# Masked attention without softmax on one core: the value projection as wide and narrow products, a bank a tile, and the last unit's second product in three pieces

## The chip, the cores and the metric

The kernel runs on one core of one Trainium2 chip. The metric is device microseconds (us) of the slowest, here the only, core; lower is better. Engine names below are those of the profile: PE is TensorE's matmul side and PEld its weight loads, DVE is VectorE, ACT is ScalarE, POOL is GpSimd, SP is SyncE, which issues most DMAs.

## What is computed

Inputs are x (8 batches, 1024 rows, 256 columns, float32), a symmetric 0/1 matrix adj (1024 x 1024) and three 256 x 256 weights.

```python
q = einsum('bnd,ed->bne', x, Wq); k = einsum('bnd,ed->bne', x, Wk); v = einsum('bnd,ed->bne', x, Wv)
rel = adj.T[None] * einsum('bnd,bmd->bnm', q, k)
rel = rel / norm(rel, axis=2, keepdims=True)
out = layernorm(x + einsum('bnm,bmd->bnd', rel, v), eps=1e-5)
```

## The kernel before, in words

**Units.** A batch is cut into two halves of 512 rows n; one half is a unit, so there are 16 units. Unit 0 and unit 1 are peeled (unit 1 is already the general form), units 2 to 13 are a loop of three trips with four units each, unit 14 is the general form again, and unit 15 (`LAST`) has code of its own. In all, 14 units run the general `unit` functions of the engines.

**Products.** PE multiplies in fp32r. Each float operand is kept as a rounded part `_hi` and a remainder `_lo`, and each product is three matmuls: hi with hi, hi with lo, lo with hi. Wq and Wk are folded into one matrix g at the start. Per unit PE does: two tiles y (g times x, 6 matmuls of 512 columns each); eight score tiles s0 to s7 (`scores`, 128 rows m by 512 columns n, 6 matmuls each) into a ring of four PSUM banks; eight steps rx0 to rx7 of the product of x with the masked scores (`rel_x`, 6 matmuls each), which add up in the two banks `zt[0]` and `zt[1]` (the two halves d of the depth 256); and four projections with Wv, `finish(p, n)`, one for each tile n of 128 rows. A projection has contraction over both depth halves d: for each d it multiplies zt_hi with wv_hi, zt_hi with wv_lo and zt_lo with wv_hi, six matmuls of 256 columns that add up in half of a bank `fin` (two tiles share a bank). The projections of unit u-1, called p, are done within unit u.

**The other engines.** For score tile j DVE multiplies by adj in place (`mask`), ACT rounds the result into rel_hi and then squares it, DVE takes the remainder rel_lo (`rel_split`, which waits for the square too and frees the ring bank), and POOL adds the square to a running sum (`add_square`). At the end of a unit DVE reduces and transposes that sum into `fin[1]` (`column_sums`), folds it twice (`move_sums`, `fold_sums`) and copies it into `normsq` (`spread_sums`, four copies); POOL raises it to the power -1/2 (`inverse_norm`). zt is split into zt_hi (ACT) and zt_lo (DVE). After a projection DVE computes x + fin * rnorm (`add_x`), takes mean and variance (`tile_stats`, `tile_aggr`), adds eps (`variance`); POOL takes the power -1/2 (`inverse_deviation`), DVE computes the shift (`shift_of`), ACT normalises four tiles in the unit after, and SP stores them.

**What sets the order.** Each engine's instructions run in the order written by hand in its functions `unit` and `last`, and semaphores tie the engines together. PE's order in `unit` (line 455) is s0, rx6 and rx7 of p between s1 and s2, y0, s3, rx0, finish 0 and 1, s4, rx1, finish 2 and 3, s5, rx2, y1, s6, rx3, s7, rx4, rx5. A tile may be written when the tile four places earlier in the ring has been split (`wait_bank`, line 321); `rel_x` of tile m waits for its `rel_split` (line 392); `finish` 0 waits for zt_lo, 2 for `spread_sums` (since column sums and projections 2 and 3 share `fin[1]`) and 0 and 2 for the additions of the unit before (lines 427 to 445). DVE's order is in lines 921 to 968 and, for the last unit, 970 to 1033.

**The last unit.** Unit 15 has no y to make. `last_rel_x(m, c)` (line 410) does the product for half c of the columns n at a time, with 256-column matmuls, so that the first half is ready for its split early; the order is written out in lines 481 to 510. Its four projections go to ring banks, and one of its four tiles (n = 1) is scaled on ACT and added on POOL (lines 661 to 664 and 765 to 768), since DVE adds the others. Stores of the four tiles are issued one by one, three by SP and one by ACT.

Of the kernel before, what the change touches and what calls it, by code (L numbers as in the profile page):

```python
# [13 lines left out]
P = 128  # L14
KT = D // P
# [68 lines left out]
def build(nc, x, xT, adj, wqk, wvT, out):  # L84
    ctx = ExitStack()
    with ctx:  # L86
# [91 lines left out]
        x_added = sem("x_added")  # L178
        stats_done = sem("stats_done")
# [5 lines left out]
        last_scaled = sem("last_scaled")  # L185
        last_added = sem("last_added")
# [23 lines left out]
        def fin_of(w, n):  # L210
# [4 lines left out]
        def zt_half(t, c):  # L215
            return t[:, :, c * D:(c + 1) * D]

        def zt_last(c):
            return zt[c][:, :].rearrange("p (d n) -> p d n", d=KT)

        colsum = fin[1][:, 0:COLS]
        scaled = sq[0][:, 0:D]
# [4 lines left out]
        def _(sp):  # L227
# [64 lines left out]
            for n in range(NT - 1):  # L292
                sp.wait_ge(normalised, LAST * NT + n + 1)
                sp.dma_start(unit_rows(out_rows, LAST)[:, n, :], xo[1][:, n, :]).then_inc(stored[1], 16)
# [4 lines left out]
        def _(pe):  # L299
# [110 lines left out]
            def last_rel_x(m, c):  # L410

                h = LAST % 2
                pe.wait_ge(lo_done, s_order(LAST, m) + 1)
                if m == 0:
                    pe.wait_ge(zt_lo_done, LAST * KT - 1 + c)
                n_ = slice(c * D, (c + 1) * D)
                rh, rl = rel_hi[h][:, m, n_], rel_lo[h][:, m, n_]
                for d in range(KT):
                    d_ = slice(d * P, (d + 1) * P)
                    o = zt[c][:, d * D:(d + 1) * D]  # L420
                    mm(o, xn_hi[:, m, d_], rh, m == 0 and d == 0, False, True)
                    mm(o, xn_hi[:, m, d_], rl, False, False, True)
                    last = mm(o, xn_lo[:, m, d_], rh, False, m == MT - 1, True)
                if m == MT - 1:
                    last.then_inc(z_full, 1)

            def finish(w, n):
# [27 lines left out]
            def unit(u, k):  # L455
# [21 lines left out]
                scores(u, k, 7)  # L477
# [3 lines left out]
            def last(u, k):  # L481
# [21 lines left out]
                for m in range(3, MT):  # L503
                    last_rel_x(m, 0)
                last_rel_x(3, 1)
                last_rel_x(4, 1)
                for m in range(5, MT):
                    last_rel_x(m, 1)
                for n in range(NT):
                    finish(u, n)  # L510
# [7 lines left out]
        def _(act):  # L518
# [65 lines left out]
            def split_zt_half(c):  # L584
                act.wait_ge(z_full, LAST * KT + (c + 1))
                to_hi(zt_half(zt_hi, c), zt_last(c)).then_inc(zt_hi_done, 1)
# [57 lines left out]
            def last(u, k):  # L644
# [11 lines left out]
                split_zt_half(0)  # L656
                for n in range(NT):
                    normalise(u - 1, (k - 1) % BODY, n)
                split_zt_half(1)

                act.wait_ge(fin_full, u * NT + 2)
                act.wait_ge(rnorm_done, u + 1)
                act.wait_ge(added, UNITS * ADDS)
                nc.scalar.activation(scaled, fin_of(u, 1), ACT.Copy, scale=rnorm[k % 2][:, 1:2]).then_inc(last_scaled, 1)
# [6 lines left out]
                act.wait_ge(last_normalised, 1)  # L671
                nc.scalar.dma_start(unit_rows(out_rows, u)[:, NT - 1, :], xo[1][:, NT - 1, :]).then_inc(stored[1], 16)
# [9 lines left out]
        def _(pool):  # L682
# [48 lines left out]
            def unit(u, k):  # L731
                odd = k % 2
                add_square(u, k, 1)
                if not odd:
# [18 lines left out]
                inverse_deviation(u - 1, (k - 1) % BODY, 0, NT, u)  # L753
                add_square(u, k, 7)

            def last(u, k):
                for j in (1, 2, 3):
                    add_square(u, k, j)
                inverse_norm(u - 1, (k - 1) % BODY)
                add_square(u, k, 4)  # L760
                inverse_deviation(u - 1, (k - 1) % BODY, 0, NT, u)
                for j in (5, 6, 7):
# [302 lines left out]
```

## Time and profile before

| what | value |
|---|---|
| median of 3 runs | 455.65 us (454.79 to 456.57) |
| the profiled execution's own time | 455.94 us |
| its span in the profile | 453.7 us |
| granted TensorE clock, mean | 0.997 of full |
| PE busy | 445.7 us, 98% of the span, 2184 matmuls |
| PEld, DVE, ACT, POOL busy | 83%, 66%, 53%, 56% |

The span is what the profiler sees between the first and the last instruction; 2.2 us of the execution's time lie around it. Busy shares of PE must be read with care: matmuls overlap, and each is listed longer than the distance to the next. So the time that a matmul costs is read from the starts of two that follow each other. A row of the timeline gives start, duration, engine, line, operation, output and inputs, shapes and count; what stands in brackets is how long the engine was idle before it and what ended the wait.

### The profile page before, as it was taken

Reading aid. Unit: us, or ns where it says so; the run is one execution under the profiler, and the core shown is the slowest. Engines: PE = TensorE matmul, PEld = TensorE weight load, DVE = VectorE, ACT = ScalarE, POOL = GpSimd, SP = SyncE. Lnnn points to the kernel's source line nnn. Section 1 sums busy time; section 2 is a strip of 40 time slices with the busy share of each in tenths; the row PEclk is TensorE's granted clock in tenths of the full one; section 3 lists DMA queues with packets and bytes.
Section 4 is the critical chain, followed back from the end, with each engine's and each line's share of the span. In section 5 each row is a group of like instructions: output and inputs, shape, how many; then the busy total and the mean of one; then the engine's idle time right before and its main releaser. Section 6 shows DMA issues by size and latency. Waiting matters only on the chain.

```text
span 453.7 us, 7324 instructions
## 1 busy us (share of the span) xinstructions
PE 445.7 (98%) x2184; PEld 378.3 (83%) x2184; DVE 298.0 (66%) x697; ACT 239.1 (53%) x451; POOL 256.3 (56%) x213
## 2 busy tenths in 40 slices
PE   8999999999999999999999999999999999999994
PEld 7888888888888888888888888888888888888994
DVE  3757757576575766757567575766747577575874
ACT  3755445465563745645465464654556455463643
POOL 2693557655475564756547465673647735564542
PEclk9999999999999999999999999999999999999998
DMA  6930103304042031411214121141302304020022
GB/s 235 405 112 12 48 1 107 127 1 139 4 152 78 33 107 46 139 46 46 92 46 139 46 94 45 46 139 46 132 7 92 122 17 139 1 70 25 0 94 93
DMA packets 11251, 37.72 MB, mean 83 GB/s; under 512 B 1248, under 2 KB 1760, under 8 KB 11232
## 3 DMA queue, kind: packets, MB, share of 16 engines
q1 hardware_dynamic: 11088, 37.36, 23.6%
q8 instruction: 9, 0.15, 0.1%
q10 hardware_dynamic: 144, 0.13, 0.1%
q14 instruction: 10, 0.08, 0.1%
HBM read 29.10 MB, written 8.39 MB: 83 GB/s over the span
## 4 chain that ended last, share of the span: by engine, by line
PE 98%; DMA 1%; DVE 0%; issue 0%; POOLq 0%; POOL 0%; ACT 0%
PE ring L302 49%; PE zt L302 39%; PE fin L302 10%; DMA wqk_sb<-wqk 1%; POOLq L86 0%; POOL rstd L693 0%; ACT xo L669 0%; DVE xo L870 0%; DVE stats L880 0%; DVE meanvar L886 0%; DVE var_eps L890 0%; DVE shift L902 0%
## 5 line engine op out<-in xcount | busy, mean ns | idle before, releaser
L701 POOL TENSOR_TENSOR sqsum<-sqsum,sq 128x512 f32<-128x512 f32 x112 | 145.6, 1300 | 163.1 <-ACT sq L574 162.8
L520 ACT ACTIVATE rel_hi<-ring 128x512 fp32r<-128x512 f32 x128 | 76.8, 600 | 192.4 <-DVE ring L807 192.2
L783 DVE TENSOR_TENSOR rel_lo<-ring,rel_hi 128x512 fp32r<-128x512 f32 x128 | 88.4, 690 | 104.4 <-ACT sq L574 96.0
L807 DVE TENSOR_TENSOR ring<-ring,adj_sb 128x512 f32<-128x512 f32 x128 | 88.2, 689 | 31.7 <-PE ring L302 29.9
L302 PE MATMUL zt<-rel_hi,xn_hi 128*128 128x512 f32 (+1 forms) x272 | 102.5, 377 | 0.0
L302 PE MATMUL zt<-rel_hi,xn_lo 128*128 128x512 f32 (+1 forms) x272 | 102.4, 376 | 0.0
L302 PE MATMUL zt<-rel_lo,xn_hi 128*128 128x512 f32 (+1 forms) x272 | 102.4, 376 | 0.0
L302 PE MATMUL ring<-y_hi,xt_hi 128*128 128x512 f32 x256 | 100.0, 391 | 0.0
L302 PE MATMUL ring<-y_lo,xt_hi 128*128 128x512 f32 x256 | 100.0, 390 | 0.0
L302 PE MATMUL ring<-y_hi,xt_lo 128*128 128x512 f32 x256 | 99.6, 389 | 0.0
L574 ACT ACTIVATE sq<-ring 128x512 f32<-128x512 f32 x112 | 66.4, 593 | 0.0
L302 PEld LDWEIGHTS zt<-rel_hi,xn_hi 128*128 128x128 f32 x272 | 51.2, 188 | 9.7
L302 PEld LDWEIGHTS zt<-rel_lo,xn_hi 128*128 128x128 f32 x272 | 51.2, 188 | 9.4
L302 PEld LDWEIGHTS zt<-rel_hi,xn_lo 128*128 128x128 f32 x272 | 51.2, 188 | 9.4
L302 PEld LDWEIGHTS ring<-y_hi,xt_lo 128*128 128x128 f32 x256 | 48.1, 188 | 10.2
L302 PEld LDWEIGHTS ring<-y_hi,xt_hi 128*128 128x128 f32 x256 | 48.2, 188 | 9.1
L302 PEld LDWEIGHTS ring<-y_lo,xt_hi 128*128 128x128 f32 x256 | 48.2, 188 | 8.8
L302 PE MATMUL fin<-wv_hl,zt_hi 128*128 128x256 f32 x240 | 44.3, 282 | 0.0
L302 PEld LDWEIGHTS fin<-wv_hl,zt_hi 128*128 128x128 f32 x240 | 39.2, 191 | 2.2
L716 POOL TENSOR_TENSOR xn_lo<-raw,xn_hi 128x512 fp32r<-128x512 f32 x28 | 36.3, 1295 | 0.0
L708 POOL TENSOR_TENSOR xt_lo<-raw,xt_hi 128x512 fp32r<-128x512 f32 x28 | 36.2, 1292 | 0.0
L302 PE MATMUL fin<-wv_hl,zt_lo 128*128 128x256 f32 x120 | 34.0, 283 | 0.0
(56 smaller groups left out, 469.3 us busy)
## 6 DMA issues: line engine op xcount, KB each, us to landing
xo<-x SPq DMA_DIRECT2D x16, 512.0 KB, 3.4
out<-xo SPq DMA_DIRECT2D x15, 512.0 KB, 2.6
raw<-xT SPq DMA_DIRECT2D x14, 512.0 KB, 3.9
raw<-x SPq DMA_DIRECT2D x14, 512.0 KB, 3.4
adj_sb<-adj SPq DMA_DIRECT2D x8, 512.0 KB, 8.4
raw<-xT SPq DMA_DIRECT2D x4, 256.0 KB, 5.4
wqk_sb<-wqk SPq DMA_DIRECT2D x2, 256.0 KB, 3.0
out<-xo SPq DMA_DIRECT2D x3, 128.0 KB, 1.9
```

The lines of the kernel that those rows point to most:

```text
L302: return nc.tensor.matmul(o, l, r, start=start, stop=stop, skip_group_check=shared)
L520: return nc.scalar.activation(dst, src, ACT.Copy)
L574: nc.scalar.activation(dst[:, :], ring[s_bank(u, k, j)][:, :], ACT.Square).then_inc(squared, 1)
L701: nc.gpsimd.tensor_tensor(sqsum[h][:, :], sqsum[h][:, :], sq[(ADDS * h + j - 1) % 2][:, :], ALU.add).then_inc(added, 1)
L708: nc.gpsimd.tensor_tensor(xt_piece(xt_lo[nb], i), raw_xt(i), xt_piece(xt_hi[nb], i).bitcast(F32), ALU.subtract).then_inc(xt_lo_done, 1)
L716: nc.gpsimd.tensor_tensor(xn_piece(xn_lo, i), raw_xn(u, i), xn_piece(xn_hi, i).bitcast(F32), ALU.subtract).then_inc(xn_lo_done, 1)
L783: return nc.vector.tensor_tensor(dst, src, hi.bitcast(F32), ALU.subtract)
L807: nc.vector.tensor_tensor(t, t, adj_sb[:, j, (k % 2) * HALF:(k % 2 + 1) * HALF], ALU.mult).then_inc(masked, 1)
```

## The change

The projection of tile n now has a whole bank, `fin[n % 2]`. For each depth half, zt_hi is multiplied by wv_hi and wv_lo side by side, one matmul of 512 columns, and zt_lo by wv_hi, one of 256 columns. The left half of the bank then holds the sum of hi with hi and lo with hi, the right half hi with lo, and DVE adds them to x in two instructions, `add_main` and `add_cross`. The projections move behind score tile 4: 0 and 1 straight after s4, 2 after rx2, 3 after rx3. Projection 1 waits for `spread_sums`, 2 and 3 for `add_cross` of the tile two before. The statistics of tile 3 and the variance move into the unit after, with POOL's `inverse_deviation`. In the last unit the product comes in three pieces (depth half 0 with all 512 columns; depth half 1 with columns 0 to 255; depth half 1 with columns 256 to 511), and DVE does all four additions.

```diff
-            return fin[n // 2][:, (n % 2) * D:(n % 2 + 1) * D]
+            return fin[n % 2][:, part * D:(part + 1) * D]
...
+        LAST_PIECES = ((0, 0, HALF), (1, 0, D), (1, D, HALF))
...
             def finish(w, n):
-                if at(w, LAST):
-                    pe.wait_ge(zt_lo_done, w * KT + (n // 2 + 1))
-                elif n == 0:
+                if n == 0:
                     pe.wait_ge(zt_lo_done, w * KT + KT)
...
-                if n % 2 == 0 and not (at(w, 0) or at(w, LAST)):
-                    pe.wait_ge(x_added, w * NT + (n + 2 - NT))
-                if n == 2 and not at(w, LAST):
+                if n == 1:
                     pe.wait_ge(normsq_done, w * QB + QB)
+                if n >= 2:
+                    pe.wait_ge(x_added, w * NT + (n - 1))
                 n_ = slice(n * P, (n + 1) * P)
-                o = fin_of(w, n)
+                w_ = [wv_hl[:, d, :, :].rearrange("p h e -> p (h e)") for d in range(KT)]
+                mm(fin[n % 2][:, :], zt_hi[:, 0, n_], w_[0], True, False)
                 for d in range(KT):
-                    mm(o, zt_hi[:, d, n_], wv_hl[:, d, 0, :], d == 0, False)
-                    mm(o, zt_hi[:, d, n_], wv_hl[:, d, 1, :], False, False)
-                    last = mm(o, zt_lo[:, d, n_], wv_hl[:, d, 0, :], False, d == KT - 1)
+                    mm(fin_of(w, n), zt_lo[:, d, n_], wv_hl[:, d, 0, :], False, False)
+                last = mm(fin[n % 2][:, :], zt_hi[:, 1, n_], w_[1], False, True)
                 last.then_inc(fin_full, 1)
...
                 rel_x(u, k, 0)
+                scores(u, k, 4)
                 finish(p, 0)
                 finish(p, 1)
-                scores(u, k, 4)
                 rel_x(u, k, 1)
-                finish(p, 2)
-                finish(p, 3)
                 scores(u, k, 5)
                 rel_x(u, k, 2)
+                finish(p, 2)
                 project_y(w, kw, 1)
                 scores(u, k, 6)
                 rel_x(u, k, 3)
+                finish(p, 3)
                 scores(u, k, 7)
...
                 last_rel_x(0, 0)
-                last_rel_x(0, 1)
+                last_rel_x(1, 0)
                 finish(p, 0)
                 finish(p, 1)
-                last_rel_x(1, 0)
+                last_rel_x(0, 1)
                 last_rel_x(1, 1)
+                scores(u, k, 5)
                 finish(p, 2)
+                last_rel_x(0, 2)
+                last_rel_x(1, 2)
+                scores(u, k, 6)
                 finish(p, 3)
-                scores(u, k, 5)
-                last_rel_x(2, 0)
-                last_rel_x(2, 1)
-                scores(u, k, 6)
+                last_rel_x(0, 3)
                 scores(u, k, 7)
...
+                for m in (4, 5, 6):
+                    last_rel_x(0, m)
+                for m in (3, 4, 5, 6):
+                    last_rel_x(1, m)
+                last_rel_x(0, 7)
+                last_rel_x(1, 7)
+                for m in range(6):
+                    last_rel_x(2, m)
+                last_finish(0, 0, KT)
+                last_finish(1, 0, KT)
+                last_rel_x(2, 6)
+                last_rel_x(2, 7)
+                for d in range(KT):
+                    last_finish(2, d, d + 1)
+                    last_finish(3, d, d + 1)
...
             def unit(u, k):
                 odd = k % 2
                 add_square(u, k, 1)
+                if not at(u, 1):
+                    inverse_deviation(u - 2, k, 0, NT, u - 1)
...
-                inverse_deviation(u - 1, (k - 1) % BODY, 0, NT, u)
                 add_square(u, k, 7)
...
                 mask(u, k, 0)
+                if not at(u, 1):
+                    wait_stats(u - 2, 3)
                 column_sums(p, kp)
+                if not at(u, 1):
+                    tile_aggr(u - 2, k, 3)
+                    variance(u - 2, k, 0, NT)
                 rel_split(u, k, 0)
...
                 rel_split(u, k, 3)
-                add_x(p, kp, 0)
-                add_x(p, kp, 1)
                 mask(u, k, 4)
+                add_main(p, kp, 0)
+                add_main(p, kp, 1)
+                rel_split(u, k, 4)
+                add_cross(p, kp, 0)
+                add_cross(p, kp, 1)
+                mask(u, k, 5)
                 tile_stats(p, kp, 0)
-                rel_split(u, k, 4)
+                rel_split(u, k, 5)
                 tile_stats(p, kp, 1)
                 wait_stats(p, 0)
-                add_x(p, kp, 2)
+                add_main(p, kp, 2)
                 tile_aggr(p, kp, 0)
                 wait_stats(p, 1)
-                add_x(p, kp, 3)
+                y_split(w, kw, 1)
                 tile_aggr(p, kp, 1)
-                mask(u, k, 5)
+                add_cross(p, kp, 2)
+                mask(u, k, 6)
                 tile_stats(p, kp, 2)
-                rel_split(u, k, 5)
+                rel_split(u, k, 6)
                 wait_stats(p, 2)
+                mask(u, k, 7)
+                tile_aggr(p, kp, 2)
+                add_main(p, kp, 3)
+                add_cross(p, kp, 3)
+                rel_split(u, k, 7)
                 tile_stats(p, kp, 3)
...
```

DVE's new order in the last unit, after `rel_split` of tiles 3 and 4, is: main 0, main 1, cross 0, cross 1, mask 5, stats 0 and 1, rel_split 5, main 2, aggr 0, cross 2, aggr 1, mask 6, stats 2, rel_split 6, main 3, cross 3, aggr 2, mask 7, stats 3, rel_split 7, aggr 3, variance, column sums with both folds and `spread_sums`, the zt_lo split of piece 0, `shift_of` of unit 14, the split of piece 1; then for unit 15: main 0, stats 0, main 1, aggr 0, stats 1, the split of piece 2 in two parts of 128 columns, aggr 1, variance of tiles 0 and 1, main 2, stats 2, shift 0 and 1, main 3, aggr 2, variance of tile 2, stats 3, shift of tile 2 (which waits for POOL), aggr 3, variance of tile 3 (POOL again) and the normalising of tile 3. `shift_of` of unit 13 moves from ahead of `column_sums` to between `spread_sums` and mask 4. The ACT scaling and POOL addition of tile 1 are removed.

## Rows read from the trace of the kernel before

**Rows 1.** The page: busy engines, and the chain that ended last by engine.

```profile
PE 445.7 (98%) x2184; PEld 378.3 (83%) x2184; DVE 298.0 (66%) x697; ACT 239.1 (53%) x451; POOL 256.3 (56%) x213
...
PE 98%; DMA 1%; DVE 0%; issue 0%; POOLq 0%; POOL 0%; ACT 0%
```

**Rows 2.** Timeline of PE in one general unit: start, duration, what.

```profile
196.77 0.39 PE L302 MATMUL ring<-y_hi,xt_hi 128*128 128x512 f32 x1
...
207.65 0.40 PE L302 MATMUL fin<-wv_hl,zt_hi 128*128 128x256 f32 x2
...
209.08 0.40 PE L302 MATMUL ring<-y_hi,xt_hi 128*128 128x512 f32 x1
...
210.47 0.39 PE L302 MATMUL zt<-rel_hi,xn_hi 128*128 128x512 f32 x1
```

**Rows 3.** Windows: that unit's busy time by engine.

```profile
196.77:224.17 27.40, 27.40 (x133) 23.14 (x132) 18.25 (x44) 14.28 (x27) 14.77 (x13) 1.00 0.22 77
```

**Rows 4.** Timeline of DVE and ACT in that unit; in brackets the idle time before.

```profile
198.33 0.70 DVE L807 TENSOR_TENSOR ring<-ring,adj_sb 128x512 f32<-128x512 f32 x1 [1.46 <-PE ring L302]
198.94 0.72 DVE L835 TRANSPOSE_TENSOR_REDUCE fin<-sqsum 128x16 f32<-128x512 f32 x1
200.25 0.69 DVE L783 TENSOR_TENSOR rel_lo<-ring,rel_hi 128x512 fp32r<-128x512 f32 x1 [0.60 <-ACT sqsum L574]
...
208.71 0.69 DVE L858 COPY normsq<-fin 32x4 f32<-32x4 f32 x4
...
210.01 0.69 DVE L783 TENSOR_TENSOR rel_lo<-ring,rel_hi 128x512 fp32r<-128x512 f32 x1 [0.42 <-ACT sq L574]
...
209.79 2.08 ACT L592 ACTIVATE xo<-xo,shift,rstd 128x256 f32<-128x256 f32 x4
```

**Rows 5.** Groups by line and form: count, busy us, mean ns of one, idle us before.

```profile
L870 DVE SCALAR_TENSOR_TENSOR xo<-fin,rnorm,xo 128x256 f32<-128x256 f32 x60 | 26.8, 469 | 0.2
...
L886 DVE BATCH_NORM_AGGREGATE meanvar<-stats 128x2 f32<-128x6 f32 x64 | 10.5, 169 | 0.1
...
L693 POOL TENSOR_TENSOR rstd<-var_eps,minus_half 128x4 f32<-128x4 f32 x15 | 15.3, 1018 | 3.0 <-DVE var_eps L890 3.0
...
L520 ACT ACTIVATE g_hi<-fin 128x256 fp32r<-128x256 f32 x2 | 0.8, 384 | 5.1 <-PE fin L302 5.1
```

**Rows 6.** Timeline of PE and PEld in the last unit.

```profile
425.49 0.28 PE L302 MATMUL zt<-rel_hi,xn_hi 128*128 128x256 f32 x1
...
436.81 0.28 PE L302 MATMUL zt<-rel_hi,xn_hi 128*128 128x256 f32 x1
...
445.66 0.30 PEld L302 LDWEIGHTS ring<-wv_hl,zt_hi 128*128 128x128 f32 x2 [0.18 <-DVE zt_lo L783]
...
447.07 0.28 PE L302 MATMUL ring<-wv_hl,zt_lo 128*128 128x256 f32 x1
```

**Rows 7.** Timeline of DVE in the last unit.

```profile
428.89 0.69 DVE L783 TENSOR_TENSOR rel_lo<-ring,rel_hi 128x512 fp32r<-128x512 f32 x1 [0.50 <-ACT sq L574]
429.50 0.87 DVE L870 SCALAR_TENSOR_TENSOR xo<-fin,rnorm,xo 128x256 f32<-128x256 f32 x2
...
437.01 0.70 DVE L807 TENSOR_TENSOR ring<-ring,adj_sb 128x512 f32<-128x512 f32 x1
...
438.93 0.69 DVE L783 TENSOR_TENSOR rel_lo<-ring,rel_hi 128x512 fp32r<-128x512 f32 x1
...
440.33 0.73 DVE L835 TRANSPOSE_TENSOR_REDUCE fin<-sqsum 128x16 f32<-128x512 f32 x1 [0.70 <-POOL sqsum L701]
...
442.50 0.70 DVE L858 COPY normsq<-fin 32x4 f32<-32x4 f32 x4
...
444.91 0.69 DVE L783 TENSOR_TENSOR zt_lo<-zt,zt_hi 128x512 fp32r<-128x512 f32 x1 [1.71 <-ACT zt_hi L520]
```

**Rows 8.** Timeline of the kernel's end.

```profile
449.71 0.70 POOL L693 TENSOR_TENSOR rstd<-var_eps,minus_half 128x2 f32<-128x2 f32 x1 [0.95 <-DVE var_eps L890]
...
450.64 0.60 ACT L669 ACTIVATE xo<-xo,shift,rstd 128x256 f32<-128x256 f32 x1 [0.30 <-DVE shift L902]
```

More of the change, by code:

```diff
@@ L291, in _ @@
             store(UNITS - 2, 0)
-            for n in range(NT - 1):
-                sp.wait_ge(normalised, LAST * NT + n + 1)
+            for n in (0, 1, 3):
+                if n == 3:
+                    sp.wait_ge(last_normalised, 1)
+                else:
+                    sp.wait_ge(normalised, LAST * NT + n + 1)
                 sp.dma_start(unit_rows(out_rows, LAST)[:, n, :], xo[1][:, n, :]).then_inc(stored[1], 16)
@@ L414, in last_rel_x, with last_finish @@
                 if m == 0:
[L415 to L423, printed above, removed]
+                    if i == 2:
+                        pe.wait_ge(x_added, LAST * NT - 1)
+                    else:
+                        pe.wait_ge(zt_lo_done, LAST * KT - 1 + i)
+                d, n0, n1 = LAST_PIECES[i]
+                e_ = slice(d * P, (d + 1) * P)
+                rh, rl = rel_hi[h][:, m, n0:n1], rel_lo[h][:, m, n0:n1]
+                o = zt_last(i)
+                mm(o, xn_hi[:, m, e_], rh, m == 0, False)
+                mm(o, xn_hi[:, m, e_], rl, False, False)
+                last = mm(o, xn_lo[:, m, e_], rh, False, m == MT - 1)
                 if m == MT - 1:
                     last.then_inc(z_full, 1)
+            def last_finish(n, d0, d1):
+                n_ = slice(n * P, (n + 1) * P)
+                o = fin_of(LAST, n)
+                pe.wait_ge(zt_lo_done, LAST * KT + (1 if d1 == 1 else max(n + 1, 2)))
+                for d in range(d0, d1):
+                    mm(o, zt_hi[:, d, n_], wv_hl[:, d, 0, :], d == 0, False)
+                    mm(o, zt_hi[:, d, n_], wv_hl[:, d, 1, :], False, False)
+                    last = mm(o, zt_lo[:, d, n_], wv_hl[:, d, 0, :], False, d == KT - 1)
+                if d1 == KT:
+                    last.then_inc(fin_full, 1)
             def finish(w, n):
-                if at(w, LAST):
-                    pe.wait_ge(zt_lo_done, w * KT + (n // 2 + 1))
-                elif n == 0:
+                if n == 0:
                     pe.wait_ge(zt_lo_done, w * KT + KT)
@@ L655, in last @@
                     split_tile(u, k, j)
-                split_zt_half(0)
+                for i in range(2):
+                    split_zt_part(i)
                 for n in range(NT):
                     normalise(u - 1, (k - 1) % BODY, n)
[L659 to L664, printed above, removed]
+                split_zt_part(2)
                 for n in range(NT - 1):
@@ L823, in zt_split, with zt_split_part @@
                 to_lo(zt_lo[:, d, :], zt[d][:, :], zt_hi[:, d, :]).then_inc(zt_lo_done, 1)
[L825 to L827 removed]
+            def zt_split_part(i, c=slice(None)):
+                dve.wait_ge(zt_hi_done, LAST * KT + (i + 1))
+                to_lo(zt_part(zt_lo, i, c), zt_last(i)[:, c], zt_part(zt_hi, i, c)).then_inc(zt_lo_done, 1)
             def column_sums(w, kw):
@@ L972, in last @@
                 mask(u, k, 0)
-                shift_of(u - 2, k)
+                wait_stats(u - 2, 3)
                 column_sums(p, kp)
+                tile_aggr(u - 2, k, 3)
+                variance(u - 2, k, 0, NT)
                 mask(u, k, 1)
@@ new lines, in last @@
+                add_cross(p, kp, 0)
+                add_cross(p, kp, 1)
+                mask(u, k, 5)
+                tile_stats(p, kp, 0)
+                tile_stats(p, kp, 1)
+                wait_stats(p, 1)
+                rel_split(u, k, 5)
+                add_main(p, kp, 2)
+                tile_aggr(p, kp, 0)
+                add_cross(p, kp, 2)
+                tile_aggr(p, kp, 1)
+                mask(u, k, 6)
+                tile_stats(p, kp, 2)
+                rel_split(u, k, 6)
@@ new lines, in last @@
+                add_main(p, kp, 3)
+                wait_stats(p, 2)
+                add_cross(p, kp, 3)
+                tile_aggr(p, kp, 2)
+                mask(u, k, 7)
+                tile_stats(p, kp, 3)
+                rel_split(u, k, 7)
+                wait_stats(p, 3)
+                tile_aggr(p, kp, 3)
+                variance(p, kp, 0, NT)
+                column_sums(u, k)
+                for i in range(2):
+                    move_sums(u, i)
+                    fold_sums(u, i)
@@ L1017, in last @@
+                spread_sums(u)
+                zt_split_part(0)
+                shift_of(p, kp)
+                zt_split_part(1)
+                add_main(u, k, 0)
                 tile_stats(u, k, 0)
-                add_x(u, k, 2)
+                add_main(u, k, 1)
+                wait_stats(u, 0)
+                tile_aggr(u, k, 0)
                 tile_stats(u, k, 1)
+                for n in range(2):
+                    zt_split_part(2, slice(n * P, (n + 1) * P))
                 wait_stats(u, 1)
-                tile_aggr(u, k, 0)
@@ L1022, in last @@
                 tile_aggr(u, k, 1)
                 variance(u, k, 0, 2)
+                add_main(u, k, 2)
                 tile_stats(u, k, 2)
-                add_x(u, k, 3)
+                last_shift(0, 2)
+                add_main(u, k, 3)
+                wait_stats(u, 2)
+                tile_aggr(u, k, 2)
+                variance(u, k, 2, 3)
                 tile_stats(u, k, 3)
-                last_shift(0, 2)
+                last_shift(2, 3)
                 wait_stats(u, 3)
-                tile_aggr(u, k, 2)
@@ L1030, in last @@
                 tile_aggr(u, k, 3)
-                variance(u, k, 2, 4)
-                last_shift(2, 3)
+                variance(u, k, 3, 4)
                 last_normalise(3)
```

108 lines of the change are left out of this document (34 added, 74 removed).

## The prediction

> **What bounds the kernel now.** First the page: PE is busy for 98% of the span, and 98% of the chain of waits lies on it, so what counts is the distance between matmul starts, and whether PE ever waits [rows 1]. Then PE's timeline in one of the 14 general units, which starts at 196.77 and, by the windows, lasts 27.40 us [rows 2, 3]. All times in a general unit below count from that start. From its start to the first projection lie 48 matmuls of 512 columns in 10.88 us, 0.2267 each. The 12 projections of 256 columns take 1.43 us, 0.119 each. The six matmuls of 512 columns behind them take 1.39 us instead of 1.36, so 0.03 us is lost behind such a group. A 512-column matmul thus costs 0.012 us less than two of 256. Third the windows again: DVE is busy for 18.25 us of the unit, and idles because it waits for others [rows 3, 4]. Last the end: PE starts its last matmul at 447.07, and the last normalising ends at 451.24, 2.5 us before the span's end [rows 6, 8].
>
> **The general unit, PE.** Removed are 24 matmuls of 256 columns, 2.86 us, and two losses of 0.03. Added are four times two of 512 and two of 256: 4 x (2 x 0.2267 + 2 x 0.119) = 2.77 us. That is 0.09 saved. No row shows what is lost behind two narrow matmuls among wide ones: nothing at best, 0.03 behind each of the four groups, as behind the group of twelve, at worst. Against the old 0.06 a unit therefore gains 0.03 to 0.15 us; I take the middle, 0.09, since a group of two stands between none and twelve. Over 14 units: 0.4 to 2.1, taken 1.3 us.
>
> The gain rests on the 0.012 us that a matmul costs beside its columns; the rows show it as 2 x 0.119 - 0.2267. Here a rule speaks against the change. The Trainium skill, page "TensorE: Matmul & The Clock Gate", section "Wait — 56ns, not 53.3ns?", gives a warm matmul a fixed cost of only about 2.5 ns. By it (an estimate) the eight matmuls fewer are worth 0.02 us a unit and 0.3 us in all, against the 1.3 of the rows; the trace doesn't agree with it here.
>
> **The general unit, the waits.** They must not take this back, and PE reaches each new wait at a known time. How late may a release be? At the end the split of zt_lo ends at 445.60; the weights held up by it load at 445.66 and, loaded twice within 0.30, at 445.77, so the matmul runs about 0.17 us behind the release [rows 6, 7].
>
> Projection 1 waits for the copies into normsq, which end at 209.40 - 196.77 = 12.63 [rows 4]; it could run at 12.80. PE comes there after nine tiles of 1.36 and projection 0 (0.69): 12.93. Margin 0.13. In front of those copies DVE gets an aggregate and a variance, 0.17 each with a short wait between [rows 5]; they stand behind the column sums, where DVE idles 0.60 us before the next split [rows 4]. So they cost nothing, and without that cover would move the copies by some 0.4.
>
> Projection 2 waits for cross 0. The split of tile 3 starts at 13.24; mask 4 follows 0.6 later, then main 0 and 1 at 14.45 and 14.84 (two additions take 0.87, so 0.4 apart [rows 7]). The split of tile 4 waits for ACT, whose four normalisings last until 15.10 [rows 4]; from there to the split it takes 1.22, as today from mask 7's end at 437.71 to its split at 438.93 [rows 7]. So the split starts at 16.3, cross 0 runs from 16.9 to 17.4, and the projection could run at 17.55; PE is there at 12.24 + 2 x 0.69 + 3 x 1.36 = 17.70. Margin 0.15. Projection 3 has 4 us more.
>
> DVE gains four additions of 0.47 [rows 5], 1.6 us as they overlap, behind PE's needs: after the last split of the unit it is free at about 27.7, and the next score tile comes at 28.8 (today it idles 1.46 there). POOL's power moves behind the first addition of squares, into a gap of over 2 us, and the column sums no longer wait for it. ACT, SP and the DMAs keep their order.
>
> **The last unit.** Nominally PE gains 0.8 us: 48 of its 96 narrow product matmuls become 24 wide ones (0.3), projections and losses give 0.2, and the old wait for zt_lo 0.25. But DVE works in order, and four of its releases now come late. Times are those of the trace of before, from PE's first product at 425.49 [rows 6].
>
> (1) Projection 2 of unit 14 waits for cross 0. The split of tile 4 starts at 428.89 today, the additions at 429.50 [rows 7]; the shift, moved ahead, makes that 428.97 and 429.58. Main 0, main 1, cross 0 at 0.39 apart: cross 0 ends at 430.83, so the projection runs at 431.00. PE is there at 425.49 + 0.68 + 0.36 + 1.39 + 1.04 + 1.36 = 430.32. It waits 0.68. With that, s7 is finished at 436.82, as today (436.81).
>
> (2) DVE: mask 5 at 431.14, its split 1.92 later (as 437.01 to 438.93 today), main 2, aggregate, cross 2, aggregate, mask 6 at 434.64, its split at 436.55, main 3 at 437.16, cross 3, which waits for it, at 437.66, aggregate, mask 7 at 438.14. Today mask 7 starts at 437.01: main 3 and cross 3 stand between. Split 7 starts at 440.05 instead of 438.93, and product step 7 can run at 440.91, where PE is at 436.82 + 2.04 + 1.44 = 440.30. It waits 0.61.
>
> (3) The column sums follow their last square and start at 441.4 instead of 440.33. From there to the last copy it is 2.87 today with a split of 0.6 between [rows 7], so 2.3: 443.65. Only then come the zt_lo splits of piece 0 and, behind a shift, of piece 1, until 444.66. The last unit's projection 0 runs at 444.83 instead of 440.91 + 0.68 + 0.36 + 2.15 = 444.10. It waits 0.73.
>
> (4) Two projections (1.43) and the last product steps (0.72) end at 446.98, the first halves of projections 2 and 3 at 447.70. Rounding (0.2 until ACT sees it, 0.38 as the other rounding of 256 columns [rows 5]) and the first part of the split (about 0.28, from 0.69 for 512 columns) end at 447.88, so the second half runs at 448.05: 0.35 waited. PE ends at 448.77; today at 447.07 + 0.12 = 447.19.
>
> From there: main 2 at 448.6, statistics, shift, main 3 at 449.55, aggregate and variance until 450.3, POOL 0.70, the shift that waits for it, aggregate, variance, POOL again 0.70, normalising 0.41: 452.8. That is 4.0 us behind PE's end, as today's 4.05; two waits for POOL in a row use up what the removed ACT and POOL step gives. Bounds of the last unit: PE's 1.6 us later at worst; POOL's power, 1.02 for four columns and 0.70 for two [rows 5, 8], should take some 0.15 less for one, twice, and with another half microsecond of error in the chain 0.7 remain. I take 1.2, with the shorter power.
>
> **Sum.** -1.3 + 1.2 = -0.1 us. The profiled execution's 455.94 becomes 455.8; it lies 0.3 above the median of the three runs, so I forecast 455.5 for the median.
>
> **Rivals.** *The last unit runs as PE's order says* (0.2). If the four waits, 2.4 us together, don't come, PE ends 0.8 earlier, at 446.4, and the result is -1.3 - 0.8: 453.5. For it: each is a difference of two sums of a dozen rows. Against: each step of DVE's order is in the code, and the durations are of this stretch.
>
> *Projection 1 waits in every unit* (0.12). The margin of 0.13 is the smallest. If the copies into normsq come 0.35 later, since the aggregate and variance don't fit in front of the split, PE waits 0.2 in 14 units, 3.1 us, and the result is 3.1 - 1.3 + 1.2 = +3.0: 458.6. It decides against the change by over 0.5% from copies that end at 12.93 instead of 12.63. For it: every split waits for ACT, so an early delay is passed on. Against: the 0.60 us of idle time.
>
> *The wide product saves nothing* (0.08): 0.239 us, as two narrow ones. Then only the last unit's cost is left, 1.2: 456.8. Against it stand 48 matmuls in a row at 0.2267 and twelve at 0.119, so I give it little. The fixed cost of the Trainium skill's page "TensorE: Matmul & The Clock Gate" points this way; by it the time would be 456.6.
>
> **Numbers.** My forecast has a chance of 0.6. Its bounds, -2.1 + 0.7 and -0.4 + 1.6, give 454.2 to 456.9; the range reaches to the first rival below and most of the way to the second above: 453.3 to 457.4. What a measurement of this kernel can tell from no change is about 0.5%, 2.3 us. Faster by more needs no waits in the last unit and a gain above the middle: 0.11. Slower by more needs most of the second rival: 0.08. Else no difference: 0.81.
>
> **What would show it.** Right: general units 27.25 to 27.37 us long, with PE without gaps, copies into normsq ending at 12.6; in the last unit mask 7 some 1.1 us behind the end of s7, PE's waits at projection 2 of unit 14, product step 7, the last unit's projection 0 and the second halves, and PE's end about 6.2 us before the end of the span. Wrong: gaps at projection 1 or 2 in the general units, units of 27.4, or a last unit from the start of s0 to the end of the span not longer than today's 37.7.

## The result

| | before | after |
|---|---|---|
| median of 9 runs each | 455.17 us (454.79 to 456.57) | 456.60 us (455.90 to 456.98) |
| ratio, 95% interval | | 1.0021 [1.0011, 1.0031] |
| the profiled execution | 455.94 us, span 453.7 | 456.21 us, span 454.4 |

The change costs 1.0 us by the ratio (0.5 to 1.4 by its interval) and 1.4 us by the medians: less than 0.5%, but clearly more than nothing, and on the other side of the forecast, which was 0.1 us less.

**The page after**, busy time and instructions of each engine and the chain that ended last, beside [rows 1]:

```profile
PE 443.8 (98%) x2040; PEld 369.3 (81%) x2040; DVE 323.0 (71%) x761; ACT 237.4 (52%) x451; POOL 255.8 (56%) x213
...
DVE 1%; PE 1%; issue 0%; POOLq 0%; POOL 0%; ACT 0%
```

PE has 144 matmuls and 1.9 us of busy time less, in a longer span. The chain, 98% PE before, is now followed back only to 443.15, so it says nothing of the units. It ends there at a point where DVE, not PE, is the late one.

**Windows after**: a general unit (beside [rows 3]), unit 14, the last general one, and the stretch from the start of the last unit to the end of the span. Behind the bounds and the length stand the busy times of PE, PEld, DVE, ACT and POOL:

```profile
195.50:222.80 27.30, 27.30 (x125) 22.71 (x124) 19.79 (x48) 14.14 (x27) 14.77 (x13) 1.00 0.21 77
386.60:414.17 27.57, 27.57 (x126) 22.71 (x124) 19.72 (x48) 14.15 (x27) 14.76 (x13) 1.00 0.11 39
414.17:454.40 40.23, 31.74 (x173) 26.86 (x171) 29.00 (x81) 16.65 (x32) 15.48 (x15) 0.97 0.15 53
```

The reader is to see three things. A general unit takes 27.30 us instead of 27.40, and 13 of the 14 do. Unit 14 takes 27.57. The last stretch takes 40.23 us where the kernel before took 453.7 - 415.97 = 37.73. Together, 13 x -0.10 + 0.17 + 2.5 = +1.4 us from the start of unit 1 to the end of the span. That is not yet the whole execution: the time outside the span falls from 2.2 us (2.1 to 2.3 in the 39 runs of before beside the experiments) to 1.8 in all nine runs of after. With these -0.4 the change comes to +1.0, as the ratio says; that the medians say 1.4 too is no confirmation of the sum. What shortens the time outside the span no run shows. (The profiled execution of after shows only 0.7 in its span since it reaches unit 1 at 31.70 instead of 32.37, where no part of the change lies; in the traces of the experiments this start lies between 31.28 and 32.27.)

**PE in a general unit after** (timeline, beside [rows 2]): the first score tile, projections 0 and 1, and the next unit's first score tile.

```profile
195.50 0.39 PE L311 MATMUL ring<-y_hi,xt_hi 128*128 128x512 f32 x1
...
207.74 0.39 PE L311 MATMUL fin<-wv_hl,zt_hi 128*128 128x512 f32 x1
...
208.20 0.63 PE L311 MATMUL fin<-wv_hl,zt_hi 128*128 128x512 f32 x2
...
222.80 0.39 PE L311 MATMUL ring<-y_hi,xt_hi 128*128 128x512 f32 x1
```

**DVE in the same unit after** (timeline, beside [rows 4]): the moved aggregate and variance, the split behind them, the copies into normsq, the shift, and the two cross additions.

```profile
198.29 0.14 DVE L912 BATCH_NORM_AGGREGATE meanvar<-stats 128x2 f32<-128x6 f32 x1
198.47 0.17 DVE L916 TENSOR_SCALAR var_eps<-meanvar 128x4 f32<-128x4 f32 x1
198.98 0.69 DVE L808 TENSOR_TENSOR rel_lo<-ring,rel_hi 128x512 fp32r<-128x512 f32 x1 [0.34 <-ACT sqsum L604]
...
207.44 0.69 DVE L883 COPY normsq<-fin 32x4 f32<-32x4 f32 x4
208.16 0.16 DVE L922 SCALAR_TENSOR_TENSOR shift<-meanvar,rstd 128x4 f32<-128x4 f32 x1
...
212.27 0.87 DVE L901 SCALAR_TENSOR_TENSOR xo<-fin,rnorm,xo 128x256 f32<-128x256 f32 x2
```

The copies end at 208.13, 12.63 after the unit's start, and cross 0 and 1 start at 16.77; 12.63 and 16.9 were forecast. Aggregate and variance fit into idle time. The shift takes 0.16 us.

**DVE in the last unit after** (timeline, beside [rows 7]): the shift, mask 4, the split of tile 4, the additions; then mask 7, the split of tile 7, the variance and the column sums.

```profile
425.29 1.26 DVE L922 SCALAR_TENSOR_TENSOR shift<-meanvar,rstd 128x4 f32<-128x4 f32 x1
426.48 0.68 DVE L832 TENSOR_TENSOR ring<-ring,adj_sb 128x512 f32<-128x512 f32 x1
...
428.38 0.69 DVE L808 TENSOR_TENSOR rel_lo<-ring,rel_hi 128x512 fp32r<-128x512 f32 x1 [0.63 <-ACT sq L604]
428.99 0.87 DVE L894 SCALAR_TENSOR_TENSOR xo<-fin,rnorm,xo 128x256 f32<-128x256 f32 x2
429.78 0.87 DVE L901 SCALAR_TENSOR_TENSOR xo<-fin,rnorm,xo 128x256 f32<-128x256 f32 x2
...
437.68 0.68 DVE L832 TENSOR_TENSOR ring<-ring,adj_sb 128x512 f32<-128x512 f32 x1
...
439.58 0.69 DVE L808 TENSOR_TENSOR rel_lo<-ring,rel_hi 128x512 fp32r<-128x512 f32 x1 [0.90 <-ACT sq L604]
...
440.39 0.46 DVE L916 TENSOR_SCALAR var_eps<-meanvar 128x4 f32<-128x4 f32 x1
440.86 0.73 DVE L860 TRANSPOSE_TENSOR_REDUCE fin<-sqsum 128x16 f32<-128x512 f32 x1
```

**POOL in the same stretch** (timeline): the third addition of squares and the last one, and the two powers at the end.

```profile
425.25 1.29 POOL L727 TENSOR_TENSOR sqsum<-sqsum,sq 128x512 f32<-128x512 f32 x1 [0.88 <-ACT sq L604]
...
439.55 1.27 POOL L727 TENSOR_TENSOR sqsum<-sqsum,sq 128x512 f32<-128x512 f32 x1 [2.28 <-ACT sq L604]
...
449.96 0.55 POOL L719 TENSOR_TENSOR rstd<-var_eps,minus_half 128x1 f32<-128x1 f32 x1 [1.21 <-DVE var_eps L916]
451.06 0.55 POOL L719 TENSOR_TENSOR rstd<-var_eps,minus_half 128x1 f32<-128x1 f32 x1 [0.55 <-DVE var_eps L916]
```

**PE's weight loads that wait in the last unit after** (timeline of PEld, beside [rows 6]): at projection 2 of unit 14, at product step 7, at the last unit's projection 0, and at the second halves of its projections 2 and 3. The brackets are the loads' idle times; PE's own waits differ from them by 0.06 to 0.15.

```profile
430.31 0.19 PEld L311 LDWEIGHTS fin<-wv_hl,zt_hi 128*128 128x128 f32 x1 [2.02 <-DVE xo L901]
...
440.32 0.19 PEld L311 LDWEIGHTS zt<-rel_hi,xn_hi 128*128 128x128 f32 x1 [0.61 <-DVE rel_lo L808]
...
444.33 0.30 PEld L311 LDWEIGHTS ring<-wv_hl,zt_hi 128*128 128x128 f32 x2 [0.73 <-DVE zt_lo L808]
...
447.55 0.30 PEld L311 LDWEIGHTS ring<-wv_hl,zt_hi 128*128 128x128 f32 x2 [0.29 <-DVE zt_lo L808]
```

The four waits are the four that were forecast, in their order, but the first is almost three times as long. The shift in front of it takes 1.26 us instead of 0.16. It ends at 426.55, and POOL's addition, which began 0.04 us before it, ends at 426.54. The kernel before shows the same once, in rows that the prediction did not read. This is its timeline of DVE and POOL in the last unit, with the shift of unit 14:

```profile
437.55 2.74 POOL L701 TENSOR_TENSOR sqsum<-sqsum,sq 128x512 f32<-128x512 f32 x2 [0.99 <-ACT sq L574]
...
438.22 0.66 DVE L896 SCALAR_TENSOR_TENSOR shift<-meanvar,rstd 128x4 f32<-128x4 f32 x1
438.93 0.69 DVE L783 TENSOR_TENSOR rel_lo<-ring,rel_hi 128x512 fp32r<-128x512 f32 x1
```

The first of POOL's two additions, 1.3 us of the 2.74, ends at about 438.86, the shift at 438.88. There it cost nothing, as the split behind it had to wait for the square of tile 7, which ACT ended at 438.83.

### The profile page after: what moved, and what is told of

Its sections match the earlier page's. It is cut to its first block and busy times, and to the rows that moved or that the text cites. A ratio compares the mean times of both kernels' runs of the same rounds, so it can differ in the third digit from the quotient of the medians.

```text
span 454.4 us, 7090 instructions
## 1 busy us (share of the span) xinstructions
PE 443.8 (98%) x2040; PEld 369.3 (81%) x2040; DVE 323.0 (71%) x761; ACT 237.4 (52%) x451; POOL 255.8 (56%) x213
## 5 line engine op out<-in xcount | busy, mean ns | idle before, releaser
L311 PE MATMUL zt<-rel_hi,xn_hi 128*128 128x512 f32 (+1 forms) x256 | 98.9, 386 | 0.4 <-DVE rel_lo L808 0.4
L311 PE MATMUL zt<-rel_hi,xn_lo 128*128 128x512 f32 (+1 forms) x256 | 98.7, 386 | 0.0
L311 PE MATMUL zt<-rel_lo,xn_hi 128*128 128x512 f32 (+1 forms) x256 | 98.7, 386 | 0.0
L311 PEld LDWEIGHTS zt<-rel_lo,xn_hi 128*128 128x128 f32 x256 | 48.1, 188 | 10.0
L311 PEld LDWEIGHTS zt<-rel_hi,xn_hi 128*128 128x128 f32 x256 | 48.1, 188 | 9.8 <-DVE rel_lo L808 0.6
L311 PEld LDWEIGHTS zt<-rel_hi,xn_lo 128*128 128x128 f32 x256 | 48.1, 188 | 9.7
L311 PE MATMUL fin<-wv_hl,zt_hi 128*128 128x512 f32 x120 | 45.1, 395 | 1.6 <-DVE xo L901 1.6
L622 ACT ACTIVATE xo<-xo,shift,rstd 128x256 f32<-128x256 f32 x60 | 31.1, 596 | 1.8 <-DVE shift L922 1.8
L901 DVE SCALAR_TENSOR_TENSOR xo<-fin,rnorm,xo 128x256 f32<-128x256 f32 x60 | 27.1, 472 | 0.6
```

What stands on the lines that cost most here:

```text
L311: return nc.tensor.matmul(o, l, r, start=start, stop=stop, skip_group_check=shared)
L622: nc.scalar.activation(t, t, ACT.Identity, bias=shift[kw % 2][:, n:n + 1], scale=rstd[kw % 2][:, n:n + 1]).then_inc(normalised, 1)
L901: nc.vector.scalar_tensor_tensor(t, fin_of(w, n, 1), rnorm[h][:, n:n + 1], t, ALU.mult, ALU.add).then_inc(x_added, 1)
```

## The experiments

The theory to be tested: the shift, whose two tensors both lie in SBUF, stands while POOL's addition runs, and this one stall is the difference between forecast and result; all else went as forecast. Each expectation names the rivals it was set against. "Before" has 21 runs at 455.74 us beside the first four kernels and 18 at 455.69 beside the other four, 0.5 more than beside after; so a kernel is compared with after by the ratios and by the last stretch, not by medians alone. "Last stretch" is the time from the start of the last unit's s0 to the end of the span, 40.2 in after.

**1. The shift ahead of the copies (last unit only).**

```diff
+                shift_of(u - 2, k)
                 spread_sums(p)
-                shift_of(u - 2, k)
                 mask(u, k, 4)
```

> The changed kernel with one line moved: in the last unit the shift of unit 13 stands before the four copies into normsq, not behind them, so that it falls between two additions of POOL. Theory A (a DVE operation with two inputs in SBUF stands still until POOL's running operation ends): the shift takes 0.16 us instead of 1.26, mask 4 of the last unit starts about 11.2 us after the unit's first matmul instead of 12.3, projection 2 of unit 14 waits about 0.75 us instead of 1.87, and the kernel is 1.0 to 1.2 us faster than the changed one, about 455.5. Rival B (the shift waits for its own input, POOL's power, or for something else on DVE's way): the row stays long at the new place or another takes the time, and the time stays at 456.6. Rival C (PE's wait at projection 2 does not matter, later waits take its place): the shift is short but the time stays within 0.3 of 456.6.

Measured: 455.20 us (11 runs), ratio to before 0.9990 [0.9981, 0.9999]. Timeline of DVE, and of PEld at projection 2:

```profile
424.68 0.14 DVE L922 SCALAR_TENSOR_TENSOR shift<-meanvar,rstd 128x4 f32<-128x4 f32 x1
424.75 0.70 DVE L883 COPY normsq<-fin 32x4 f32<-32x4 f32 x4
425.37 0.68 DVE L832 TENSOR_TENSOR ring<-ring,adj_sb 128x512 f32<-128x512 f32 x1
...
429.19 0.19 PEld L311 LDWEIGHTS fin<-wv_hl,zt_hi 128*128 128x128 f32 x1 [0.70 <-DVE xo L901]
```

The same instruction, 0.7 us earlier, ends before POOL's addition starts (425.36) and takes 0.14. Mask 4 starts 11.09 us into the unit instead of 12.31; the load at projection 2 waits 0.70 instead of 2.02; the last stretch is 453.3 - 414.28 = 39.0, where 37.7 + 1.2 = 38.9 was forecast. With this one line moved, the last unit does what the prediction said of it. That the time is 0.5 us below before's, and not 0.1, is for the most part the 0.4 outside the span, which all kernels of the experiments share with after.

**2. POOL's addition cut short instead.** In the last unit, POOL's third addition of squares takes one column of 512. This leaves the squares of tile 3 out of the norm for the other columns.

```diff
-                nc.gpsimd.tensor_tensor(sqsum[h][:, :], sqsum[h][:, :], sq[(ADDS * h + j - 1) % 2][:, :],
+                c_ = slice(0, 1) if at(u, LAST) and j == 3 else slice(0, HALF)
+                nc.gpsimd.tensor_tensor(sqsum[h][:, c_], sqsum[h][:, c_], sq[(ADDS * h + j - 1) % 2][:, c_],
                                         ALU.add).then_inc(added, 1)
```

> The changed kernel with nothing moved, but in the last unit POOL's third addition of squares adds 1 column instead of 512 (the squares of tile 3 are left out of the sum for the other columns). Theory A: DVE's shift, at its old place, takes about 0.16 us instead of 1.26, since POOL is idle by then, and the kernel is about 1.1 us faster than the changed one. Rival B: DVE's shift stays at 1.26, as nothing on DVE, ACT or PE has changed before it, and the time stays at 456.6.

Measured: 455.49 us (11 runs), ratio 0.9994 [0.9985, 1.0003]; last stretch 39.2. Timeline of POOL and DVE:

```profile
425.82 0.19 POOL L728 TENSOR_TENSOR sqsum<-sqsum,sq 128x1 f32<-128x1 f32 x1 [0.88 <-ACT sq L604]
```

```profile
425.86 0.16 DVE L923 SCALAR_TENSOR_TENSOR shift<-meanvar,rstd 128x4 f32<-128x4 f32 x1
```

DVE's order is that of after, and the shift again starts 0.04 us behind POOL. Only POOL's instruction is shorter, and the shift is back at 0.16. So it is POOL's instruction that it stands for, not its own place, its inputs or the copies in front of it.

**3. The shift moved under another of POOL's additions**, ahead of mask 3.

```diff
+                shift_of(u - 2, k)
...
                 spread_sums(p)
-                shift_of(u - 2, k)
```

> The shift of unit 13 stands right behind the second fold of the last unit, where POOL's second addition of squares runs (in the changed kernel's times 423.07 to 424.37, the fold ends at 423.45). Theory A: the shift takes about 0.95 us and ends within 0.05 us of the end of POOL's second addition; the copies into normsq come 0.9 later, projection 1 of unit 14 waits about 0.9, and mask 4 starts some 0.4 earlier than in the changed kernel. Rival B (the shift was long for another reason at its old place, next to the copies): 0.16 us here.

Measured: 455.45 us (one run), last stretch 39.9. Timeline of DVE, and of POOL:

```profile
422.97 1.01 DVE L922 SCALAR_TENSOR_TENSOR shift<-meanvar,rstd 128x4 f32<-128x4 f32 x1
```

```profile
422.67 1.29 POOL L727 TENSOR_TENSOR sqsum<-sqsum,sq 128x512 f32<-128x512 f32 x1
```

The stall comes along: POOL's second addition ends at 423.96, the shift at 423.98. It is as long as what is left of POOL's instruction. Here it delays the copies too, so that projection 1 waits 1.0 us, and mask 4 starts 11.95 us into the unit.

```profile
425.85 0.19 PEld L311 LDWEIGHTS fin<-wv_hl,zt_hi 128*128 128x128 f32 x1 [0.99 <-DVE normsq L883]
```

**4. The wide products as two of 256 columns each**, in the new order.

```diff
-                mm(fin[n % 2][:, :], zt_hi[:, 0, n_], w_[0], True, False)
                 for d in range(KT):
-                    mm(fin_of(w, n), zt_lo[:, d, n_], wv_hl[:, d, 0, :], False, False)
-                last = mm(fin[n % 2][:, :], zt_hi[:, 1, n_], w_[1], False, True)
+                    mm(fin_of(w, n), zt_hi[:, d, n_], wv_hl[:, d, 0, :], d == 0, False, True)
+                    mm(fin_of(w, n, 1), zt_hi[:, d, n_], wv_hl[:, d, 1, :], False, d == KT - 1, True)
+                    last = mm(fin_of(w, n), zt_lo[:, d, n_], wv_hl[:, d, 0, :], False, d == KT - 1, True)
```

> The changed kernel with all its orders and banks, but each wide product of 512 columns as two of 256: six matmuls a projection instead of four. Theory (the gain of the general units is the 0.012 us per matmul that is saved): general units take about 27.40 us instead of 27.30, and the kernel 1.2 to 1.5 us more than the changed one, near 458.0. Rival (the gain comes from the new place of the projections or the ring): units stay at 27.30 and the time at 456.6.

Measured: 458.04 us (5 runs), ratio 1.0049 [1.0035, 1.0063]. Window of a general unit:

```profile
196.41:223.83 27.42, 27.42 (x134) 23.14 (x132) 19.79 (x48) 14.15 (x27) 14.79 (x13) 1.00 0.22 76
```

0.12 us more than the 27.30 of after, for eight matmuls more: 0.015 each, where the prediction read 0.012 from the rows of before. The rival by which the wide product saves nothing falls. Each of these matmuls comes with its own weight load; which part of the 0.015 is the load's no run shows. By the fixed cost of 2.5 ns in the Trainium skill, page "TensorE: Matmul & The Clock Gate", section "Wait — 56ns, not 53.3ns?", it would have been 0.02 us a unit (an estimate); this run, like the trace of before, doesn't agree with it for these products.

**5. Projection 2 of unit 14 later** (with the edit of 1): behind piece 0 and 1 of product step 2, so that PE has other work until cross 0 is there.

```diff
                 scores(u, k, 5)
-                finish(p, 2)
                 last_rel_x(0, 2)
                 last_rel_x(1, 2)
+                finish(p, 2)
```

> The kernel with the shift ahead of the copies (first experiment), and projection 2 of unit 14 moved behind step 2 of both pieces of the last product, so that PE works instead of waiting for cross 0. Theory A (in the last unit DVE's order sets the end, not PE): PE's wait of 0.7 us at projection 2 goes, but DVE starts mask 6 and mask 7 no earlier, PE waits that much longer for split 7, and the time stays within 0.2 us of the first experiment, about 455.2. Rival B (PE's order sets the end): 0.7 us less, about 454.5.

Measured: 455.53 us (11 runs), ratio 0.9996 [0.9987, 1.0005]; last stretch 39.0, as in 1. PEld's wait at product step 7:

```profile
439.65 0.19 PEld L311 LDWEIGHTS zt<-rel_hi,xn_hi 128*128 128x128 f32 x1 [1.16 <-DVE rel_lo L808]
```

The wait at projection 2 is gone, and the one for the split of tile 7 has grown from 0.60 to 1.16. The time is only shifted to the next wait: DVE, not PE, sets this stretch.

**6. Mask 7 ahead of main 3 and cross 3** (with the edit of 1).

```diff
+                mask(u, k, 7)
                 add_main(p, kp, 3)
                 wait_stats(p, 2)
                 add_cross(p, kp, 3)
                 tile_aggr(p, kp, 2)
-                mask(u, k, 7)
+                rel_split(u, k, 7)
                 tile_stats(p, kp, 3)
-                rel_split(u, k, 7)
```

> The kernel with the shift ahead of the copies, and on DVE in the last unit mask 7 ahead of main 3 and cross 3 of unit 14, which then fill the time in which ACT rounds and squares tile 7. Theory A (main 3 and cross 3 between split 6 and mask 7 delay everything behind by about 1.07 us): PE's wait for split 7 (0.68 us) goes, column sums start about 1.0 us earlier, and the kernel is 0.9 to 1.1 us faster than the first experiment, about 454.2. Rival B (the column sums wait for POOL or ACT, not for mask 7): less than 0.3 us.

Measured: 454.26 us (8 runs), ratio 0.9973 [0.9963, 0.9984]; last stretch 38.1. No load waits for the split of tile 7 any more; the next wait, at the last unit's projection 0, goes from 0.73 to 0.45:

```profile
442.37 0.30 PEld L311 LDWEIGHTS ring<-wv_hl,zt_hi 128*128 128x128 f32 x2 [0.45 <-DVE zt_lo L808]
```

So the forecast's step (2) was right in its cause: main 3 and cross 3 in front of mask 7 cost the last unit about 0.9 us.

**7. All of it**: the edits of 1, 5 and 6; the zt_lo splits of pieces 0 and 1 into the gaps behind the two folds, ahead of the copies; that of piece 2 ahead of stats 1; the variance of tile 3 ahead of the shift of tile 2.

```diff
                 for i in range(2):
...
+                    zt_split_part(i)
                 spread_sums(u)
-                zt_split_part(0)
                 shift_of(p, kp)
-                zt_split_part(1)
...
+                for n in range(2):
+                    zt_split_part(2, slice(n * P, (n + 1) * P))
...
                 tile_stats(u, k, 1)
-                for n in range(2):
-                    zt_split_part(2, slice(n * P, (n + 1) * P))
...
-                last_shift(2, 3)
...
+                last_shift(2, 3)
```

> All of these together (shift ahead of the copies, projection 2 late, mask 7 early), and further in the last unit: the zt_lo splits of pieces 0 and 1 right behind the two folds, ahead of the copies into normsq; the split of piece 2 ahead of the statistics of tile 1; and the variance of the last tile ahead of the shift that waits for POOL. Theory: PE no longer waits except about 0.3 us for the last piece, it ends about 2.9 us earlier than in the changed kernel, and POOL's two last powers follow each other without 0.37 us between: 3.0 to 3.4 us faster than the changed kernel, near 453.3, and some 2 us faster than the kernel before. Rival: the power for the norm, which now comes after the splits, holds the first addition of the last unit, and no more than 2.4 us are won.

Measured: 453.24 us (5 runs), ratio 0.9952 [0.9939, 0.9966]; last stretch 37.3. Of the four waits one is left, the one for the last piece, longer than the 0.3 that was expected:

```profile
444.61 0.30 PEld L311 LDWEIGHTS ring<-wv_hl,zt_hi 128*128 128x128 f32 x2 [0.53 <-DVE zt_lo L808]
```

This beats both kernels: the gain of the general units is kept, and the last unit is no longer dearer than before (37.7). The rival, at most 2.4 us below after, falls: it is 3.1 by the ratios and 2.9 by the last stretches.

**8. The margin at projection 1.** An instruction of 0.41 us (the next starts 0.33 later) ahead of the copies in each of the 14 general units; its result is not used.

```diff
+        idle_stats = sb("idle_stats", [P, 6])
...
+                nc.vector.bn_stats(idle_stats[:, :], adj_sb[:, 0, 0:D])
                 spread_sums(p)
```

> The changed kernel with one extra DVE operation (statistics over 256 columns of adj into an unused tile, 0.42 us, 0.34 until the next) ahead of the copies into normsq in each of the 14 general units. Theory A (projection 1 has a margin of 0.13 us over the copies, and a matmul runs 0.17 us behind its release): general units take 0.34 - 0.13 = 0.21 us more, 27.51, and the kernel 2.9 us more. Rival B (there is more margin, or the delay is hidden): units stay at 27.30.

Measured: 458.63 us (one run). Window of a general unit, and DVE in it:

```profile
196.30:223.80 27.50, 27.50 (x126) 22.71 (x124) 20.10 (x49) 14.27 (x27) 14.80 (x13) 1.00 0.21 76
```

```profile
208.24 0.41 DVE L972 BATCH_NORM_STATS2 idle_stats<-adj_sb 128x6 f32<-128x256 f32 x1
208.57 0.68 DVE L884 COPY normsq<-fin 32x4 f32<-32x4 f32 x4
```

The copies end at 209.25, 12.95 into the unit instead of 12.63: 0.32 late. The unit is 0.20 longer, so the margin was about 0.12, where 0.13 was forecast. The rival "projection 1 waits in every unit" is a real mechanism at the point that was named for it; the change stays just on the good side.

## Why the prediction was wrong

**General unit, PE: right.** 0.10 us saved in 13 units, 0.09 forecast. Experiment 4 shows that it is the wide product that saves it: with narrow products at the new place a unit takes 27.42, no less than before's 27.40.

**General unit, waits: right, but for one unit.** Neither projection waits in 13 units, and the margin was measured (8). Unit 14 is the exception, with 27.57. DVE's first split there starts 3.87 us into the unit instead of 3.48, though by the profile its square had ended at the usual distance; the copies come 0.4 later, and projection 1, with its margin of 0.1, waits 0.3:

```profile
399.67 0.19 PEld L311 LDWEIGHTS fin<-wv_hl,zt_hi 128*128 128x128 f32 x1 [0.29 <-DVE normsq L883]
```

That is the second rival's mechanism, in one unit of 14. The kernels of experiments 1 to 7 have a unit 14 that is longer than their others too (27.55 to 27.63), that of 8 has not (27.50). Unit 14 is the first code behind the loop, but it was that in before too, where it takes 27.40 like the others; what holds DVE for 0.4 us was not tried and stays open. It costs 0.27 against the other units.

**Last unit, step (1): the step that failed.** The sentence is "the shift, moved ahead, makes that 428.97 and 429.58": the shift was costed at 0.08, with no row for it. It took 1.26 and held mask 4 and everything behind it. Split 4 began 14.21 us into the last unit instead of 13.00 (experiment 1: 12.99), the weights of projection 2 loaded at 430.31 and PE waited 1.87 (from 428.32 + 0.23 to 430.65 - 0.23) instead of 0.68. Without the stall that load waits 0.70 instead of 2.02 (experiment 1).

**Last unit, steps (2) to (4): right.** In after, PE waits 0.68 at step 7 (0.61 forecast), 0.8 at projection 0 (0.73), 0.35 at the last piece (0.35). Mask 7 starts 1.39 behind the end of s7, as the sum's own times have it (1.32); the 1.1 in the prediction's list of signs is a slip. So the four waits sum to 3.7 instead of 2.4, which is the 1.3 by which the last unit's +2.5 misses the +1.2. The end went as the 1.2 counted it: PE's last matmul ends at 448.37 and the last normalising at 452.06, 3.7 later instead of the 4.0 of the long powers; POOL's power on one column takes 0.55 instead of 0.70, and there are two of them.

**The sum.** -1.3 + 1.2 = -0.1 became -1.1 + 2.5 = +1.4 up to the span's end. Of these 1.5 the stalled shift is 1.1 to 1.2, by the last stretches of experiments 1 and 2, and unit 14's wait 0.2 to 0.3. The 0.4 less outside the span, for which the forecast had no term, hides part of it in the measured time. None of the rivals was this. The measured time lies in the range because the bounds had room for half a microsecond of error here and there, not because the case had been seen.

**Where it could have been read.** The list of that line's instructions in before gives 156, 161 and 657 ns as least, median and most: one of 15 shifts took four times the usual, under POOL's addition. The prediction took a usual one and moved it behind the copies into normsq, to a place where POOL's addition was due. Both rows stand in before's timelines of the last unit, of DVE and of POOL:

```profile
426.37 0.69 DVE L858 COPY normsq<-fin 32x4 f32<-32x4 f32 x4
```

```profile
427.05 1.29 POOL L701 TENSOR_TENSOR sqsum<-sqsum,sq 128x512 f32<-128x512 f32 x1 [0.89 <-ACT sq L574]
```

The copies end at 427.06, 0.01 us after the addition has begun.

## What to carry to other kernels

Before moving a short instruction, look at the longest of its kind in the trace, not the median, and at what POOL runs in its new place: an instruction of 0.16 us can take 1.26. Where a stretch is set by one engine's order, taking a wait of PE's away only lengthens the next (experiment 5); moving what stands in front of the instruction that others wait for shortens it (experiments 1, 6, 7). A gain in the steady units has to be weighed against what the same change costs at the end of the kernel: here 1.1 us against 2.5.

## What the runs showed of the hardware

- A DVE instruction with two SBUF tensors (the shift, 128 x 4) stood until POOL's running addition ended, to within 0.02 us: 1.26, 1.01 and 0.66 us in three places of three kernels, against 0.14 to 0.17 with that addition not running or cut to one column. Masks and splits of 512 columns, which have one tensor in PSUM, took at most 0.70 in these kernels, beside the same additions too: the split at 428.38 runs within an addition that starts at 428.36 and lasts 1.27. The Trainium skill, page "SBUF — State Buffer", section "SBUF: two separate sides", tells of an exclusive lock: VectorE with two SBUF inputs, or in a 2-port mode, and GpSimd share a pair of ports, and whichever starts first keeps it for its whole instruction. The rows with POOL's additions agree.
- The rows with POOL's power don't. This is the timeline of after in the last unit, with POOL's power and the shift of unit 14:

```profile
443.23 1.01 POOL L714 TENSOR_TENSOR rnorm<-normsq,minus_half 128x4 f32<-128x4 f32 x1 [1.27 <-DVE normsq L883]
...
443.79 0.15 DVE L922 SCALAR_TENSOR_TENSOR shift<-meanvar,rstd 128x4 f32<-128x4 f32 x1
```

The power reads SBUF too and runs until 444.24, and the shift starts and ends within it at its usual 0.15. By that rule of the Trainium skill it would have ended no earlier than 444.24. The traces of experiments 1 to 6 and 8 show the same pair, with 0.15 each time. So the hold was seen with the 512-column additions, not with this power of four columns; what makes the difference, the operation or its size, was not tried.
- The variance of after (440.39, one SBUF tensor and a constant) took 0.46 instead of 0.17 and ended at 440.85, POOL's addition at 440.82. Experiments 1 to 5 and 8 show the same, 0.46 to 0.47; in experiments 6 and 7 that addition has ended before, and it takes 0.17. It may be the same hold, by the clause on 2-port modes in that section of the Trainium skill; no run set out to test it. It cost nothing here, as the column sums behind it wait for the same addition.
- POOL's power takes 1.02, 0.69 and 0.55 us for four, two and one columns: mostly a cost that doesn't depend on the columns.
